# Two attention stages with 16-wide heads: projections without the padded or doubled columns, masked queries, and three score passes

## The edit

The projections of queries, keys and values in the small stages now make each head's 16 columns once: two tiles of queries and of keys where there were four, 256 value columns where there were 512. Only those columns of the weights are rounded and split. Two heads share 32 rows of a tile, an even and an odd one. The even head's scores use the first 16 rows of the row group; the odd head's use all 32 rows of the keys against a copy of the queries in which GpSimd has set the first 16 rows to zero ("qm"). Cross scores take three passes (hi times hi, hi times lo, lo times hi) where they took two, and the keys are split into a hi tile and a lo tile. The self stage's query scale is 0.25 where the doubled rows had asked for 0.125. The biases come by 24 small transfers on the SyncE queue where 8 of them and one whole tile came before. The order of the queues is worked out anew.

```diff
+    def small_head(self, i, r):
+        p = i % 2 ^ r // 2
+        return 8 * (i // 2) + 2 * r + p
+
+    def score_place(self, h):
+        if self.HPT == 2:
+            return h // 2, h % 2
+        return 2 * (h // 8) + h % 2, h // 2 % 4
...
+        def chunk(n, hl):
+            o, view = W[:, SLOT_OF[CHUNKS[n][0]], hl, columns(n)], raw(n)[1]
+            if half_empty(*CHUNKS[n]):
+                return o.rearrange("p (h d) -> p h d", d=16), heads_of(view, 0)
+            return o, view[:, 0:columns(n).stop - columns(n).start]
...
+        def head_rows(sh, h):
+            t, r = sh.score_place(h)
+            rows = 128 // sh.HPT
+            return slice(rows * r, rows * r + (16 if sh.HPT == 4 and t % 2 == 0 else rows))
...
-            out += [Ev("qk", s, pr + 1, 2 * odd + j) for j in range(2)]
+            out.append(Ev("qk", s, pr + 1, odd))
...
-        keys = ((0, 1), (2,), (3,), ()) if b else ((), (0,), (1,), (2, 3))
+        keys = ((0,), (1,), (), ()) if b else ((), (0,), (1,), ())
...
-        if pr < NPAIR - 1 and i in (0, 2):
-            out.append(Ev("q", s, pr + 1, 2 * odd + i // 2))
+        if pr < NPAIR - 1 and i == 0:
+            out.append(Ev("q", s, pr + 1, odd))
...
+                    cols = 256 if st.small else 512
+                    wv = [[w_view(slot, hl, col + k * ks + e.i * 512, cols) for hl in range(2)] for k in range(2)]
...
-                        for p in range(2 if s == 6 else 0):
+                        for p in range(3 if s == 6 else 0):
                             for u in us:
-                                ins = mm(pS[u % 4][0:T, 0:SP], query_parts(b, t)[p][rg], hid_hi_t[rg, k_tile(s, b, t), 0:SP],
-                                         p == 0, p == 1)
+                                ins = mm(pS[u % 4][0:T, 0:SP], query_part(b, t, p == 2)[rg],
+                                         hid_hi_t[rg, k_tile(s, b, t // 2 * 2 + (p == 1)), 0:SP], p == 0, p == 2)
...
-                    pool.tensor_scalar(part.bitcast(F32R), whole, lo_rows_sb[:, 0:1], 1.0, ALU.mult, ALU.mult).then_inc(k_part, 1)
+                    pool.tensor_scalar(hid_hi_t[:, t, 0:SP], whole, 1.0, 1.0, ALU.mult, ALU.mult).then_inc(k_part, 1)
                     pool.wait_ge(k_part, n)
-                    pool.tensor_tensor(hid_hi_t[:, k_tile(s, b, e.i), 0:SP], whole, part, ALU.subtract).then_inc(k_split, 1)
+                    pool.tensor_tensor(hid_hi_t[:, t + 1, 0:SP], whole, hid_hi_t[:, t, 0:SP].bitcast(F32), ALU.subtract).then_inc(k_split, 1)
+                elif e.kind == "qm":
+                    t = q_tile(s, 2 * b, 2 * e.i)
...
+                    pool.tensor_scalar(o, whole, lo_rows_sb[:, 0:1], 1.0, ALU.mult, ALU.mult).then_inc(qm_ready, 1)
...
-                            sp.dma_start(bias_c[64 * t:64 * t + 64, s - 5, k:k + 1], four[:, 0:16, :],
+                    for i in range(3 * s - 15, 3 * s - 12):
...
+                                sp.dma_start(bias_c[64 * t:64 * t + 64, i, k:k + 1], four[:, 0:16, :],
```

More of the change, by code:

```diff
@@ L65, with half_empty @@
 N_FIRST = 16
+def half_empty(item, c):
+    return item in (26, 29) or item in (27, 28) and c < 2
 N_LN = 10
@@ L90, in __init__ @@
         self.per = self.NS // self.NO
+    def small_head(self, i, r):
[5 more added lines that the diff above has]
+        return 2 * (h // 8) + h % 2, h // 2 % 4
     def heads(self, u):
+        if self.HPT == 2:
+            return [2 * (4 * (u // 2) + j) + u % 2 for j in range(4)] if self.G > 1 else [u]
         if self.G == 1:
[L95 to L98, removed]
+            return [self.small_head(u // 4, u % 4)]
+        return [self.small_head(i, u) for i in range(4)]
     def units(self, i):
@@ L108, in tiles @@
     def tiles(self, us):
-        return sorted({t for u in us for t, _ in self.heads(u)})
+        return sorted({h // (8 if self.HPT == 4 else 2) for u in us for h in self.heads(u)})
 STAGES = make_stages()
@@ L280, in fill @@
         if last and s == 4:
-            out += [Ev("qk", 5, 0, t) for t in ((0,), (1, 2), (3,), ())[i]]
+            out += [Ev("qk", 5, 0, t) for t in ((0,), (1,), (), ())[i]]
         if i == 2:
@@ L327, in fill @@
         out.insert(1, Ev("tb", s, b - 1))
+    if b and i == (2 if last else 3):
         out.append(Ev("wo", s, b - 1))
@@ L348, in tensor_order @@
     for n, d in enumerate(sets):
-        if d.s == 5 and d.b < 3 or d.s == 6 and d.i == 0 and d.b:
+        if d.s == 5 and d.b < 3:
             order += [held.pop(0), d]
@@ L439, in duration @@
     if engine == "sp":
-        return .06
+        return .7 if k == "bias" else .06
     if engine == "pe":
         if k == "set":
-            return 1.25 if st.self_ else .7 if st.small else 1.2 if split(e.s, e.b) else 1.75
+            return 1.25 if st.self_ else .65 if st.small else 1.2 if split(e.s, e.b) else 1.75
         if k == "trans":
@@ L448, in duration @@
         if k == "v":
-            return .01 if beside_ring(e) else 1.42 if st.self_ else .94 if e.m == 0 and values_joined(e.s, e.b, e.i) else 1.17
+            return .01 if beside_ring(e) else (.72 if st.self_ else .6) if st.small else 1.42 if st.self_ else .94 if e.m == 0 and values_joined(e.s, e.b, e.i) else 1.17
         if k == "wo":
@@ L478, in duration @@
         return 1.2 if st.self_ else .6
-    return dict(hid=1.8, lnt=1.15, k=1.65, ones=.8, rstd=.6, ctx=.9, bq=.2, xb=.7, mask=1.)[k]
+    return dict(qm=.5, hid=1.8, lnt=1.15, k=1.65, ones=.8, rstd=.6, ctx=.9, bq=.2, xb=.7, mask=1.)[k]
 def gelu_group(s, t):
@@ L595, in plan @@
             for t in SHAPES[s].tiles(us):
+                if STAGES[s].small:
+                    needs.append(("pool", Ev("qm", s, b // 2, t)))
                 if STAGES[s].self_:
@@ L617, in plan @@
                 task("dve", e._replace(kind="ql"), ("act", e))
+            if e.kind == "q" and s == 6:
+                task("pool", e._replace(kind="qm"), ("dve", e._replace(kind="ql")))
         elif e.kind == "k" and (s == 6 or split(s, b)):
@@ L800, in program @@
     split_no = number(order["pool"], "k")
+    qm_no = number(order["pool"], "qm")
     k_no = number(order["dve"], "k", "qk")
@@ L1337, in _ @@
                     else:
-                        accumulate(g[0:sh.krows, :], passes).then_inc(pieces, 1)
+                        accumulate(g[0:sh.krows, 0:cols], passes).then_inc(pieces, 1)
                 elif e.kind == "set":
@@ L1342, in _ @@
                     n = T if st.self_ else SP
-                    rows = 128 // sh.HPT
                     for us in sh.beside(e.i):
                         for t in sh.tiles(us):
+                            if st.small:
+                                wait(pe, qm_ready, qm_no[Ev("qm", s, b // 2, t)])
                             if s == 5 and b > 1:
@@ L1597, in _ @@
                 elif e.kind == "tb":
-                    wait(act, bias_in, 128)
+                    wait(act, bias_in, 384)
                     n = wos.index(Ev("wo", s, b))
@@ L1687, in _ @@
                     wait(dve, scored, queries_free(s, b, e.i))
-                    t = q_tile(s, 2 * b, e.i)
+                    t = q_tile(s, 2 * b, 2 * e.i if st.small else e.i)
                     if s == 5:
@@ L1779, in _ @@
                     n = hT_no[e]
-                    wait(dve, consts_in, 64)
+                    wait(dve, consts_in, 48)
                     wait(dve, hT_ready, n - 1)
```

123 lines of the change are left out of this document (64 added, 59 removed).

## The computation

```python
B, T, C = x.shape; S = enc.shape[1]; HD = 256 // 16        # 8, 112, 256; 375; 16
h = _layernorm(x, ln1_w, ln1_b)
q, k, v = split(h @ qkv_w + qkv_b)                          # 16 heads of 16 each
attn = softmax(causal_and_key_mask(q @ k.T * HD ** -0.5))
x = x + (attn @ v) @ proj_w + proj_b
h = _layernorm(x, ln2_w, ln2_b)
q = h @ q_w + q_b; k = enc @ k_w + k_b; v = enc @ v_w + v_b
attn = softmax(key_mask(q @ k.T * HD ** -0.5))
x = x + (attn @ v) @ out_w + out_b
x = x + gelu(_layernorm(x, ln3_w, ln3_b) @ mlp1_w + mlp1_b) @ mlp2_w + mlp2_b
```

## Where the time went without the edit

| | |
|---|---|
| time, median of 3 runs | 1613.89 us (1612.89 to 1616.92) |
| the profiled execution's span | 1608.7 us |
| TensorE (PE) busy | 1562.6 us, 97% |
| VectorE (DVE), ScalarE (ACT), GpSimd (POOL) busy | 59%, 64%, 53% |
| the chain that ended last | PE 86%, ACT 5%, DVE 4%, issue 3% |

### Profiler output for the unedited kernel

One profiled execution on the slowest core, in us unless ns is written; L12 is line 12 of the kernel. 1 busy time (PEld: TensorE's weight loads), 2 busy tenths in 40 slices (PEclk: granted clock), 3 DMA queues, 4 the chain that ended last, 5 costly groups with the idle time before them and its releaser, 6 DMA issues.

```text
span 1608.7 us, 38092 instructions
## 1 busy us (share of the span) xinstructions
PE 1562.6 (97%) x14070; PEld 1360.1 (85%) x14070; DVE 953.1 (59%) x2550; ACT 1037.5 (64%) x2964; POOL 845.3 (53%) x1396
## 2 busy tenths in 40 slices
PE   7999999999999999999999999999999998999998
PEld 6888788888889888878888889888888887788778
DVE  7665554545566655554545466654545678776674
ACT  6666666667643556666667652666766697678771
POOL 3665357666552644457676552457666524444421
PEclk9999999999999999999999999999999999999999
DMA  5332200001120100210001110100001110001000
GB/s 168 116 97 91 71 31 18 18 18 44 46 70 27 57 2 28 70 47 18 18 19 44 41 59 28 64 31 18 18 18 56 56 33 4 31 18 32 18 2 24
DMA packets 39558, 67.15 MB, mean 42 GB/s; under 512 B 7120, under 2 KB 14064, under 8 KB 39376
## 3 DMA queue, kind: packets, MB, share of 16 engines
q1 hardware_dynamic: 38800, 64.67, 12.4%
q10 hardware_dynamic: 576, 0.05, 0.0%
HBM read 59.17 MB, written 5.54 MB: 40 GB/s over the span
## 4 chain that ended last, share of the span: by engine, by line
PE 86%; ACT 5%; DVE 4%; issue 3%; POOL 1%; DMA 0%; ACTq 0%; DVEq 0%
PE pG L1201 52%; PE pG L1393 12%; PE pO L1201 12%; PE pS L1201 9%; ACT P L1574 1%; POOL P L1844 1%; PE pG L1449 1%; DVE nmax L1705 0%; DVE W L1653 0%; ACT QF_hi L1518 0%; ACT V L1560 0%; PE pG L1438 0%; DVE full L1783 0%; ACT AOT_hi L1594 0%; ACT W L1504 0%
## 5 line engine op out<-in xcount | busy, mean ns | idle before, releaser
L1844 POOL TENSOR_SCALAR P<-P,rinv 112x375 f32<-112x375 f32 (+1 forms) x640 | 326.5, 523 | 240.9 <-DVE rinv L1729 240.2
L1574 ACT ACTIVATE P<-pS,nmax 112x375 f32<-112x375 f32 (+1 forms) x640 | 308.3, 498 | 102.7 <-DVE nmax L1705 102.7
L1201 PE MATMUL pG<-hT_hi,W 128*128 128x224 f32 (+1 forms) x1408 | 317.0, 305 | 9.5 <-DVE hT_lo L1790 3.2
L1201 PEld LDWEIGHTS pG<-hT_hi,W 128*128 128x128 f32 x1408 | 238.1, 191 | 22.8 <-DVE W L1653 3.4
L1587 ACT ACTIVATE PT<-pG 125x336 f32<-125x336 f32 (+1 forms) x448 | 198.7, 469 | 87.4 <-PE pG L1393 86.9
L1201 PE MATMUL pG<-src,W 128*128 128x376 f32 (+1 forms) x1036 | 237.9, 353 | 2.3 <-DVE hid_hi_f L1667 1.1
L1393 PE MATMUL pG<-ident,P 112*125 112x112 f32 (+1 forms) x1472 | 225.9, 278 | 11.1 <-POOL P L1844 6.6
L1705 DVE TENSOR_REDUCE nmax<-pS 112x1 f32<-112x375 f32 (+1 forms) x448 | 228.2, 549 | 7.6 <-PE pS L1201 6.4
L1393 PEld LDWEIGHTS pG<-ident,P 112*125 112x125 f32 (+1 forms) x1472 | 186.1, 176 | 42.7 <-issue 9.0
L1201 PE MATMUL pG<-hT_lo,W 128*128 128x224 f32 (+1 forms) x704 | 207.6, 295 | 0.0
L1201 PEld LDWEIGHTS pG<-src,W 128*128 128x128 f32 (+1 forms) x1036 | 171.5, 188 | 30.3 <-issue 25.2
(11 more groups left out here) (139 smaller groups left out, 3009.6 us busy)
## 6 DMA issues: line engine op xcount, KB each, us to landing
wraw<-wts SPq DMA_DIRECT2D x110, 256.0 KB, 2.6
src<-ctx_split SPq DMA_DIRECT2D x64, 282.0 KB, 3.0
ctx_split<-hid_lo_t SPq DMA_DIRECT2D x8, 564.0 KB, 3.6
whole_f<-wts SPq DMA_DIRECT2D x14, 256.0 KB, 6.0
V<-ctxT SPq DMA_DIRECT2D x8, 376.0 KB, 4.2
src_half<-ctx_split SPq DMA_DIRECT2D x21, 94.0 KB, 3.1
bo_b<-bo SPq DMA_DIRECT2D x10, 112.0 KB, 3.3
out<-x SPq DMA_DIRECT2D x8, 112.0 KB, 1.9
```

Of the source, the lines that this page charges most:

```text
L1201: return nc.tensor.matmul(o, l, r, start=first, stop=last)
L1574: ins = act.activation(o, pS[U % 4][0:T, i * n:(i + 1) * n], ACT.Exp, bias=nmax[:, r, i:i + 1], accum_out=rsum[:, r, i:i + 1])
L1844: ins = pool.tensor_scalar(o, o, rinv[:, r, i:i + 1], st.nscale, ALU.mult, ALU.mult)
```

## Measured

The edit saved 1.8% of the run time.

| | before | after |
|---|---|---|
| time, median of 4 runs | 1613.76 us (1612.89 to 1616.92) | 1586.22 us (1583.19 to 1587.81) |
| ratio after to before | | 0.9821, 95% interval 0.9806 to 0.9837 |
| profiled execution's span | 1608.7 us | 1584.3 us |
| PE busy | 1562.6 us | 1523.8 us |

A forecast was written before the change was run, and what follows sets the result against it. TensorE was taken to bound both small stages. Of 17 us relieved in the self stage 11 us were to arrive, of 28 us in the cross stage 23 us: 34 us, so 1580 us, between 1567 and 1598 us.

The forecast's parts named there:

- TensorE's relief reaches the end: Both small stages: TensorE sets the end, so work taken off it, some 45 us, shortens the kernel until another engine limits.
- 0.17 us a set for that pass: Small cross stage: the third score pass costs about 0.17 us on each of 32 sets, 5.4 us in all.
- 23 us of 28 expected: Small cross stage: TensorE sheds a net 28 us, of which 23 us arrive, as ScalarE would be near 90%.
- the sum: Both small stages: projection work leaving TensorE less the third score pass, 28 us net in cross and 17 us in self.
- the share that was forecast: Small cross stage: 23 us of the 28 us net taken off TensorE reach the kernel's time.
- a ScalarE near 90% busy: Small cross stage: shortened by 28 us, it would have ScalarE near 90%, so only 23 us were taken.
- 11 us of 17 expected: Small self stage: TensorE sheds 17 us, 11 us arrive; ScalarE and VectorE keep exponentials, masks and turned probabilities.
- The counter-case: 40 small sets: longer chains idle TensorE 1.75 us more each, 70 us against 45 saved, about 1639 us; slower 0.04.

## Afterwards

### Why the prediction came out nearly right, and what was mis-sized

The forecast was 1580 us, in a range from 1567 to 1598 us; the kernel took 1586.2 us after 1613.8 us. The forecast added two gains, 11 us in the self stage and 23 us in the cross stage. "The stretch of the self stage" below runs from a row maximum near the end of the last large stage, at about 1260 us, to VectorE's last copy of the self stage's output; it holds all of that stage's projections.

**The main cause.** The kernel got faster because TensorE was relieved of projections onto doubled and empty columns. With that work put back in both small stages, the third score pass left out and the bias transfers spread, it took 1615.1 us beside 1614.8 us for the kernel before, and a steady batch of the cross stage took 22.2 us, as long as before the change. With the work put back in the cross stage alone it rose from 1586.2 to 1612.5 us, in the self stage alone to 1594.8 us. The forecast that TensorE's relief reaches the end was right.

**The durations of the parts** were right. A value tile of 256 columns took 0.60 us (forecast: half of 1.19 us), and without the third pass the kernel took 1581.4 us, 4.8 us less (forecast: 5.4 us). The forecast's 0.17 us a set for that pass does not follow from where it says it was read, 0.53 us for two passes, which would give 0.27 us; the timeline bears it out, 0.77 us for the 12 matmuls of three passes and 0.60 us for the 8 of two.

The page "TensorE: Matmul & The Clock Gate" of the Trainium skill says in its section "Why this matters for your kernels" that a matmul with few rows takes as long as a full one and that the gain lies in running several side by side on distinct row groups. The trace agrees: 12 score matmuls of 376 columns, four heads side by side, took 0.77 us, where one after another they would take about 2.1 us by our estimate (12 times 0.17 us, from a key tile's 5 full matmuls of the same width in 0.87 us). A further pass of four added 0.17 us, what one matmul takes.

**The cross stage: 23 us of 28 expected, 18.1 us saved.** Three things lie behind the difference. First, the sum put eight batches' projections into the stage, but each batch projects for the next one, and the first batch's projections run in the self stage: with the cross stage's work alone put back, the self stage grew from 70.2 to 74.4 us. So nothing of it was lost, it was saved one stage earlier, and in the cross stage itself some 24 us were removed (an estimate: seven times 4.2 us less 5.4 us). Second, in the first batch the clock fell to 0.93: it took 25.5 us, and 23.9 us in the kernel with the self stage's work put back, where the clock stayed at 1.00. With those 1.5 us the saving would be 19.6 us, 82% of 24 us, the share that was forecast. The six batches in the middle, at full clock, went from 132.1 to 115.6 us, 2.8 us each of the 3.5 us removed, about the same share. Third, the missing 0.7 us a batch was put down to a ScalarE near 90% busy. It was busy 86% (16.5 of 19.3 us), but it was the wrong engine: with 21 us of its 117 us of exponentials gone, a steady batch still took 19.1 to 19.3 us. The waits of TensorE in four steady batches (1421.8 to 1498.7 us of the kernel after; us in total, times, longest) name steps that depend on VectorE's work instead:

```profile
PE pG L1238 <- DVE hid_hi_f L1706: 1.4, 3, 0.5
PE pG L1238 <- DVE AOT_lo L1795: 1.3, 4, 0.3
PE pG L1433 <- DVE hid_hi_f L1706: 0.8, 4, 0.2
PE pS L1238 <- DVE nmax L1762: 0.6, 1, 0.6
```

That is 1.0 us a batch; in six batches of the kernel before it was 2.4 us, 0.4 us a batch. TensorE's busy time fell by 3.45 us a batch (21.70 to 18.25 us) and the period by 2.9 us (22.16 to 19.27 us); its idle time grew by the 0.6 us between, as these waits did. TensorE runs its list in a fixed order, and with less work between a result and its use it gets there before VectorE is done. No run moved a piece of work to test this.

**The self stage: 11 us of 17 expected.** The stretch of the self stage went from 125.3 to 113.7 us, 11.5 us saved, though it held the projections of the cross stage's first batch besides, some 4 us. TensorE's busy time fell by 19.1 us there, and its idle time rose from 7.6 to 15.2 us. The reason that the forecast gave, that ScalarE or VectorE would become the limit, is right for VectorE, which frees the score banks by its mask addition and maximum: TensorE's score matmuls waited 6.7 us for it where they had waited 0.3 us, and that is most of the added idle time. It holds less for ScalarE: with its exponentials merged, from 1.55 to 0.67 us a unit, the kernel took 1583.3 us where 1582.2 us was the time without (both with the biases spread out).

The timed runs alone would mislead here. With VectorE's maximum cut from 0.62 to 0.19 us TensorE waited 4.0 us less for it, but the kernel became only 2.0 us faster, about as much as its runs scatter. The clock in this stretch was 0.95 instead of 0.98, and the same matmuls kept TensorE busy for 101.1 instead of 98.6 us. With both engines relieved the kernel took 1576.8 us, 5.4 us less, and the stretch 7.7 us less. TensorE's 17 us put back cost 8.6 us of the kernel's time in the changed kernel and 9.2 us with both engines relieved; in the stretch itself they cost 12.1 and 14.3 us. The difference came back where nothing had been changed, in batches of the cross stage that ran at a clock of 1.00 instead of 0.91 to 0.93. So two things kept a part of the forecast saving away: VectorE's work on the scores, and a lower clock of TensorE once it had pauses. The clock was in no term of the forecast. The kernel before had a mean clock of 0.992 to 0.998 in 46 timed runs (median 0.994), the changed one of 0.990 to 0.995 in four (median 0.992); an estimate from this is 3 us. No run held the clock fixed, so how much of the missing time is its share stays open, and so does what is left in the stretch with both engines relieved, 9.8 us of idle time of TensorE.

Giving TensorE the mask took 20 us from VectorE and cost 9.0 us: TensorE was busy 9.4 us longer in the stretch, with 32 mask matmuls more and at a lower clock, and idle as long as before, since it now waited for ScalarE's exponentials to free the score banks instead of VectorE.

In the self stage 70.9 us of the 84 us from 1283 to 1367 us are TensorE-busy after, 78.1 us before. The Trainium skill says under "Identifying the Most-Contended Engine" in "Perfetto Trace Analysis" that matmul busy time is a poor measure of how near to its limit a kernel is. The trace agrees as far as it can show this: the row held more busy time for the same matmuls when the clock was lower (101.1 instead of 98.6 us), and it did not say how much of the removed work would come back.

**What was not in the sum: the biases.** The change loads them by 24 transfers of 0.2 KB. Twelve in a row kept the SyncE queue from 419.2 to 426.1 us, ahead of weights that the first feed-forward waited for; TensorE worked 47.2 of 50 us there instead of 49.6, and the way between two fixed points on either side took 135.0 us instead of 132.0 us. Spread out in time, the same transfers left the kernel at 1582.2 us, 4.0 us less, within 2.2 us of the forecast. That is the term the sum lacked, 3.0 us by the traces and 4.0 us by the times.

**The counter-case** was that the waits of the 40 small sets would eat more than was saved. The waits came, but smaller: 0.6 us a batch of four sets in the cross stage, and 7.6 us over the 8 sets in the stretch of the self stage, not 1.75 us a set in all 40. GpSimd's masks, which were part of that fear, made TensorE's weight loads wait once, for 1.4 us in all.

### What to carry to other kernels

- Work that is done for the next batch is counted where it runs. Before setting a forecast per stage beside a trace, look where the first batch's work lies; here one of eight batches' projections ran in the stage before.
- When the busiest engine is relieved, relieve each of the others alone and then together, and put the removed work back in each state. Then read the stretch in question in every trace, with its clock, before judging by the total: here a cut that removed 4.0 us of waits moved the time by 2.0 us, and work that cost 14.3 us in its stretch moved it by 9.2 us.
- Many tiny transfers cost their issue time on the queue they stand in (0.58 us each here). Place them where no weight or input is behind them.

### What the runs showed of the hardware that was not expected

TensorE's granted clock fell in the small self stage once TensorE had pauses: 1.00 in the kernel before over 1283 to 1367 us, 0.98 after the change, with single stretches of 10 us lower, among them the one from 1323 to 1333 us in which it was idle for 3.2 us:

```profile
1323.00:1333.00 10.00, 6.80 (x94) 5.97 (x93) 9.04 (x19) 6.49 (x21) 2.87 (x6) 0.83 0.02 4
1333.00:1343.00 10.00, 9.20 (x128) 8.14 (x126) 8.45 (x21) 8.93 (x29) 3.84 (x8) 1.00 0.02 4
```

What that costs is seen in the changed kernel with VectorE's maximum cut, in two rows of its chain: a set's 32 score matmuls took 1.85 us in a stretch of 10 us with a mean clock of 0.77, part of it at the lower level (1.2 GHz), and 0.98 us soon after, which is what they took in the kernel before at a clock of 1.00 (2.4 GHz).

```profile
1325.80 1.85 PE pS L1238 x32
...
1337.26 0.98 PE pS L1238 x32
```

So a pause of TensorE costs more than itself. The 32 products with the values behind them took 1.65 us, and 0.90 us soon after. It is not confined to the self stage: the last batch of the cross stage took 22.8 to 23.0 us in executions with a clock of 1.00 there and 24.4 to 25.3 us in others with 0.86 to 0.93. The kernel before showed both in two executions, 24.5 us at 0.91 and 22.9 us at 1.00, the second with only its self stage altered. The first batch of the cross stage took 23.9 to 24.0 us at 1.00 and 25.5 us at 0.93. Where the clock was 1.00 and nothing was changed, batches repeated within 0.3 us, so much of the scatter of the times lies in these falls of the clock and in the first 100 us of the launch.

The Trainium skill says in "TensorE: Matmul & The Clock Gate", section "What's actually happening", that the clock comes in two levels and that idleness brings the lower one; the trace agrees (0.83 in the 10 us in which TensorE was idle for 3.2 us, 1.00 in the next 10).
